# A decoder layer: the filter's shifted copies made by a skewed load, and the second addition of exponentials in the last two groups on VectorE

## The diff under test

The two DMAs of a channel that wrote shifted copies of its filter (2 x 128 x 768 and 2 x 128 x 640 values) become one that writes the unshifted row pair 128 times, 7,680 bytes each. The load then reads it with a step one value less than a row, so that partition p gets the row shifted by p; it is two DMAs in place of one. In the last two groups of a batch (g >= 6) the addition of turn 2 moves from GpSimd to VectorE, where it stands in turn 3 behind the maxima, and it counts on a semaphore of its own.

```diff
+ADD_LATE = 6
...
+        def wait_added(eng, b, g, t, pair=1):
+            if t == 2 and g >= ADD_LATE:
+                eng.wait_ge(added_late, b * 2 * (NG - ADD_LATE) + 2 * (g - ADD_LATE) + pair + 1)
+            else:
+                early = 4 * min(g, ADD_LATE) + 2 * max(g - ADD_LATE, 0)
+                eng.wait_ge(added, b * (2 * NG + 2 * ADD_LATE) + early + 2 * t - 2 + pair + 1)
...
-                    for t in (1, 2):
+                    for t in (1, 2)[:2 if g < ADD_LATE else 1]:
                         for pair in range(2):
-                            n = 4 * g + 2 * t - 2 + pair
                             pool.wait_ge(exp_done, b * 64 + 2 * (4 * g + t) + pair + 1)
                             if t == 1:
                                 pool.wait_ge(av_tick, b * 32 + 4 * g + 1)
                             else:
-                                pool.wait_ge(added, b * 32 + n - 1)
+                                wait_added(pool, b, g, 1, pair)
...
+                def add_block(g):
+                    for pair in range(2):
+                        dve.wait_ge(exp_done, b * 64 + 2 * (4 * g + 2) + pair + 1)
+                        wait_added(dve, b, g, 1, pair)
+                        heads = slice(2 * pair, 2 * pair + 2)
+                        nc.vector.tensor_tensor(base[:, g % 2, heads, :], base[:, g % 2, heads, :], block_of(g, 2)[:, heads, :],
+                                                ALU.add).then_inc(added_late, 1)
...
+                        if t == 3 and g >= ADD_LATE:
+                            add_block(g)
                         if g == NG - 1:
                             mem_mix(3, t)
...
-def copy_toeplitz(sp, k_pad, toeplitz, toe_done, h):
-    for at, width, dst in ((P, K_T * P, 0), (P + D + P, K_S * P, K_T * P)):
-        row = k_pad[h, 0, at:]
-        shifted = bass.AP(row.tensor, row.offset, [[K_W, 2], [-1, P], [1, width]])
-        sp.dma_start(toeplitz[h, :, :, dst:dst + width].rearrange("p n e -> n p e"), shifted).then_inc(toe_done[h % 4], 16)
+def copy_filter(sp, k_pad, k_rows, rows_done, h):
+    row = k_pad[h, 0, :]
+    repeated = bass.AP(row.tensor, row.offset, [[0, P], [1, 2 * K_W]])
+    sp.dma_start(k_rows[h], repeated).then_inc(rows_done[h % 4], 16)
+
+def skewed(k_rows, h, at, width):
+    row = k_rows[h, 0, at:]
+    return bass.AP(row.tensor, row.offset, [[2 * K_W - 1, P], [K_W, 2], [1, width]])
...
             def load_filter(h, q):
-                sp.wait_ge(toe_done[h % 4], 32 * (h // 4 + 1))
-                sp.dma_start(toe[:, q, :, :], toeplitz[h]).then_inc(t_in[q], 16)
+                sp.wait_ge(rows_done[h % 4], 16 * (h // 4 + 1))
+                for at, width, dst in ((P, K_T * P, 0), (P + D + P, K_S * P, K_T * P)):
+                    sp.dma_start(toe[:, q, :, dst:dst + width], skewed(k_rows, h, at, width)).then_inc(t_in[q], 16)
...
-                pe.wait_ge(t_in[q], pair_count(h, q))
+                pe.wait_ge(t_in[q], 2 * pair_count(h, q))
```

More of the change, by code:

```diff
@@ L130, with attention_phase @@
 CHUNKS = [4, 0, 1, 2, 3, 5]
-def attention_phase(nc, x, W_T, memory, memory_norm, memory_weight, k, ident, ident_in, k_pad, toeplitz, toe_done, head_sums, x1, nb):
+def attention_phase(nc, x, W_T, memory, memory_norm, memory_weight, k, ident, ident_in, k_pad, k_rows, rows_done, head_sums, x1, nb):
     with ExitStack() as ctx:
@@ L214, in attention_phase @@
         added = sem("a_added")
+        added_late = sem("a_added_late")
         oT_done = sem("a_oT_done")
@@ L380, in batch @@
                     if not has_next and 2 <= g < 2 + TOE_AHEAD:
-                        copy_toeplitz(sp, k_pad, toeplitz, toe_done, g - 2)
+                        copy_filter(sp, k_pad, k_rows, rows_done, g - 2)
                 turn_sums(b * NG + NG - 1, b * FILLS + AT["sums", NG - 1])
@@ L576, in summed @@
                         if not first:
-                            pe.wait_ge(added, b * 32 + 4 * g + 4)
+                            wait_added(pe, b, g, 2)
                         for j in range(4):
@@ L693, in batch @@
                                 act.wait_ge(av_tick, b * 32 + 4 * (back // 3) + back % 3 + 2)
-                                act.wait_ge(added, b * 32 + 4 * (back // 3) + 2 * (back % 3) + 2)
+                                if back >= 0:
+                                    wait_added(act, b, back // 3, back % 3 + 1)
+                                else:
+                                    wait_added(act, b - 1, NG - 1, back % 3 + 1)
                         for pair in range(2):
@@ L908, with conv_phase @@
 W_ORDER = [4, 5, 6, 7, 0, 1, 2, 3]
-def conv_phase(nc, x1, ctx_in, ctx_T, k_pad, toeplitz, toe_done, skip, ident, group_in, x2, absmax, moments, weight_T, weight_scale, w_hi, w_lo, nh):
+def conv_phase(nc, x1, ctx_in, ctx_T, k_pad, k_rows, rows_done, skip, ident, group_in, x2, absmax, moments, weight_T, weight_scale, w_hi, w_lo, nh):
     NL = D // P
@@ L1068, in channel @@
                 if h + TOE_AHEAD < nh:
-                    copy_toeplitz(sp, k_pad, toeplitz, toe_done, h + TOE_AHEAD)
+                    copy_filter(sp, k_pad, k_rows, rows_done, h + TOE_AHEAD)
                 if not has_next:
@@ L1723, in decoder_layer @@
     k_pad = nc.dram_tensor("filter_halves", [NHC, 2, K_W], F16).ap()
-    toeplitz = nc.dram_tensor("toeplitz_halves", [NHC, P, 2, (K_T + K_S) * P], F16).ap()
+    k_rows = nc.dram_tensor("filter_rows", [NHC, P, 2 * K_W], F16).ap()
     with (
[L1726 to L1729, removed]
+        nc.semaphore("rows_done0") as rows_done0,
+        nc.semaphore("rows_done1") as rows_done1,
+        nc.semaphore("rows_done2") as rows_done2,
+        nc.semaphore("rows_done3") as rows_done3,
         nc.sbuf_tensor("ident", [P, P], F32) as ident,
     ):
-        toe_done = [toe_done0, toe_done1, toe_done2, toe_done3]
-        attention_phase(nc, x, W_T, memory, memory_norm, memory_weight, k, ident, ident_in, k_pad, toeplitz, toe_done, head_sums, x1, B)
+        rows_done = [rows_done0, rows_done1, rows_done2, rows_done3]
+        attention_phase(nc, x, W_T, memory, memory_norm, memory_weight, k, ident, ident_in, k_pad, k_rows, rows_done, head_sums, x1, B)
         with (
@@ L1739, in decoder_layer @@
         ):
-            conv_phase(nc, x1, context, context_T, k_pad, toeplitz, toe_done, skip, ident, group, x2, absmax, moments, weight, weight_scale,
+            conv_phase(nc, x1, context, context_T, k_pad, k_rows, rows_done, skip, ident, group, x2, absmax, moments, weight, weight_scale,
                        w_hi, w_lo, NHC)
```

## The computation

```python
x = x + attn(layernorm(x), Wq, Wk, Wv, memory, memory_norm, memory_weight)
x = x + conv(layernorm(x), k, bias=fside_S2_0, x1=ctx_2048, x2=ctx_2048, num_heads=8)
x = x + ffn(layernorm(x), weight, weight_scale, bias)

# attn: 32 query heads of 32 columns, 8 key heads
scores = einsum('bsqhd,bthd->bqhst', qh, kh) / sqrt(32)
a_dot  = einsum('bqhst,bthd->bsqhd', softmax(scores), vh)
sigma  = elu(q.reshape(b, s, 4, 256))
a_mem  = sigma @ memory / (sigma @ memory_norm)
out    = a_dot * (1 - w) + a_mem * w              # w = sigmoid(memory_weight)

# conv: a causal convolution over L = 1024 columns, one filter k[h] for each of 64 channels h
kv  = vr[:, :, :, None, :] * x2r[:, :, None, :, :]
y   = irfft(rfft(kv, n=2L) * rfft(k, n=2L))[..., :L] + kv * skip
out = einsum('bhijl,bhil->bhjl', y, x1r)

# ffn: x is rounded to fp8 by one scale for the whole tensor, then out = x_q @ w.T + bias
```

## Where the time went without the edit

| | |
|---|---|
| median of three runs | 6607.71 us (6604.26 to 6612.19) |
| the profiled execution | 6610.6 us, span 6608.7 us |
| TensorE (PE) busy | 6349.4 us, 96% |
| VectorE (DVE) busy | 5241.7 us, 79% |
| GpSimd (POOL) busy | 3704.6 us, 56% |
| ScalarE (ACT) busy | 2926.2 us, 44% |
| DMA, mean over the span | 80 GB/s |

### Its profile

One profiled execution on the slowest core, in us unless ns is written; L12 is line 12 of the kernel. 1 busy time (PEld: TensorE's weight loads), 2 busy tenths in 40 slices (PEclk: granted clock), 3 DMA queues, 4 the chain that ended last, 5 costly groups with the idle time before them and its releaser, 6 DMA issues. The chain is left out here.

```text
span 6608.7 us, 98868 instructions
## 1 busy us (share of the span) xinstructions
PE 6349.4 (96%) x33540; PEld 2802.4 (42%) x33540; DVE 5241.7 (79%) x6957; ACT 2926.2 (44%) x3826; POOL 3704.6 (56%) x2011
## 2 busy tenths in 40 slices
PE   6999999999999999998799999999999999999899
PEld 3433344433334443333244444444444444444344
DVE  6666776666777666675599999999999999998787
ACT  3444544444444444443454444444444444444111
POOL 2565555555555556553466766766666666666000
PEclk9999999999999999999899999999999999999999
DMA  4222222322222232222222222222222222222677
GB/s 128 71 66 61 51 68 69 73 68 63 57 62 67 70 73 65 61 42 53 71 73 87 80 71 86 81 72 85 81 74 83 81 76 81 82 79 70 159 183 174
DMA packets 698905, 528.38 MB, mean 80 GB/s; under 512 B 497456, under 2 KB 598320, under 8 KB 698480
## 3 DMA queue, kind: packets, MB, share of 16 engines
q1 hardware_dynamic: 698480, 522.47, 29.7%
HBM read 306.35 MB, written 148.34 MB: 69 GB/s over the span
## 5 line engine op out<-in xcount | busy, mean ns | idle before, releaser
L1114 POOL TENSOR_TENSOR c_z<-c_z 128x1024 f32<-128x1024 f32 (+1 forms) x512 | 1096.5, 2142 | 845.5 <-DVE c_z L1389 825.1
L440 POOL TENSOR_TENSOR a_base<-a_base,a_probs 128x1024 f32<-128x1024 f32 x512 | 1209.9, 2397 | 631.6 <-PE a_ps L568 556.7
L775 DVE TENSOR_REDUCE a_max<-a_ps 128x1 f32<-128x512 f32 x2048 | 1320.0, 684 | 190.8 <-PE a_ps L480 187.7
L1177 PE MATMUL c_y<-c_u_hi,c_toe 128*128 128x512 f16 x3584 | 1359.7, 379 | 7.0 <-DVE c_z L1389 4.7
L1178 PE MATMUL c_y<-c_u_lo,c_toe 128*128 128x512 f16 x3584 | 1359.6, 379 | 0.0
L1179 PE MATMUL c_y<-c_u_hi,c_toe 128*128 128x512 f16 x3584 | 1359.4, 379 | 0.0
L697 ACT ACTIVATE a_probs<-a_score 128x1024 f32<-128x1024 f32 x768 | 771.3, 1023 | 533.3 <-PE a_score L556 470.4
L1389 DVE TENSOR_TENSOR c_z<-c_y,c_cT 128x512 f32<-128x512 f32 x1024 | 679.6, 682 | 178.1 <-PE c_y L1179 173.3
L1268 ACT ACTIVATE c_u_hi<-c_u 128x1024 f16<-128x1024 f32 x512 | 539.9, 1054 | 600.8 <-DVE c_u L1363 591.4
L1381 DVE TENSOR_TENSOR c_u_lo<-c_u,c_u_hi 128x1024 f16<-128x1024 f32 x512 | 761.0, 1496 | 3.0 <-ACT c_u_hi L1268 3.0
L480 PE MATMUL a_ps<-a_ks,a_qs 96*128 96x512 f16 x2048 | 748.6, 383 | 3.3 <-DVE a_max L775 1.1
(11 more groups left out here) (158 smaller groups left out, 9491.2 us busy)
## 6 DMA issues: line engine op xcount, KB each, us to landing
c_toe<-toeplitz_halves SPq DMA_DIRECT2D x64, 704.0 KB, 5.6
a_xin<-in_x SPq DMA_DIRECT2D x64, 512.0 KB, 4.7
a_xres<-in_x SPq DMA_DIRECT2D x32, 1024.0 KB, 5.9
a_qs<-a_qk_hi SPq DMA_DIRECT2D x512, 64.0 KB, 2.0
x_rows<-a_xres SPq DMA_DIRECT2D x32, 1024.0 KB, 4.4
c_xr<-x_rows SPq DMA_DIRECT2D x64, 512.0 KB, 7.0
c_cT<-in_ctx_T SPq DMA_DIRECT2D x64, 512.0 KB, 3.7
c_cr<-in_ctx SPq DMA_DIRECT2D x64, 512.0 KB, 5.1
```

The costliest lines, as they stand in the source:

```text
L440: nc.gpsimd.tensor_tensor(base[:, g % 2, heads, :], base[:, g % 2, heads, :], block_of(g, t)[:, heads, :], ALU.add).then_inc(added, 1)
L775: nc.vector.reduce_max(maxima[:, g % 2, chunk, c:c + 1], bank[:, :], AX_X).then_inc(freed, 1)
L1114: nc.gpsimd.tensor_tensor(zz[:, :, 0:width], zz[:, :, 0:width], zz[:, :, width:2 * width], ALU.add).then_inc(tree_step, 1)
L1177: nc.tensor.matmul(out[:, :], w_hi, hi[:, cols], start=first, stop=False, skip_group_check=True)
```

## On the chip

Faster: a run takes 0.61% less time than it did.

The kernel took 6569.9 us (median of four runs, 6566.97 to 6571.29) against 6609.95 us before (four runs, 6604.26 to 6614.39). The ratio is 0.9939, with a 95% interval of 0.9922 to 0.9957: 40 us, or 0.6%, faster. The forecast was 6568.

The account below looks back on a forecast made before the run. TensorE, busy 96% of the span, was taken to bound both big phases. Waits 31 us, clock 5 and additions 5, less 1 for the convolution's first load, gave 40 us less: 6568 us, range 6553 to 6586.

Parts of the forecast that it names:

- two engines did the old copy: Attention's last batch: two of sixteen DMA engines carry the old copy, about 14 us; all share the new, 4 to 8 us.
- the waits would shrink from 11.3 to about 1 us each: Last attention batch: TensorE's three waits for the row of maxima, behind filter copies, nearly vanish, saving 3 x 10.3 = 31 us.
- some 5 us of half clock behind these waits: Last attention batch: TensorE restarts at half clock for 3 to 4 us after each long wait; about 5 us come back.
- the first filter load of the convolution might cost 1 us: Convolution phase: copies and skewed loads gain nothing there, and the first load may cost 1 us.
- the additions would be worth 5 us: Attention batches: additions moved from GpSimd to VectorE were counted as 5 us of gain.
- TensorE's wait of 0.6 us per batch: Attention, each of 16 batches: TensorE's wait for GpSimd's additions into a_base goes away, up to 9.6 us.
- VectorE might hold up GpSimd: Attention's late groups: VectorE stretches GpSimd's additions, 16 x 1.2 = 19 us, or 39 us in both groups; slower kernel 0.03.
- all this adds up to 40 us: Whole kernel: 31 + 5 + 5 - 1 = 40 us gained, 6568 us; faster 0.93, same 0.04, slower 0.03.

## Looking back

### Why the prediction was right

**The main cause.** The change made the kernel 40 us faster (6609.95 to 6569.9 us, ratio 0.9939 with an interval of 0.9922 to 0.9957) because the filter's copy, which stands ahead of a small urgent load in the same DMA queue three times in the last attention batch, now runs on all DMA engines and no longer on two, and so is over in 3.5 us and not 15.4. With the filter part alone the kernel had the same ratio, 0.9939, and with the additions alone 0.9996. The three groups of heads that carry a copy shrank from 81.7 to 42.9 us, which is 38.8.

**That two engines did the old copy, since its outermost dimension was 2.** Right. While the first old copy's packets ran, for 15.4 us where 14 were reckoned with, the engines were 0.13 busy at 47 GB/s, with two packets under way at a time on average, and while the first new one's ran 0.88 busy at 280 GB/s, with some 13. With the new copy's dimensions swapped, so that 2 is outermost, they were 0.13 busy at 52 GB/s again, TensorE waited three times for up to 16.4 us, and the kernel took 6626.8 us, more than before the change. The swap also halves the packets to 3,840 bytes, but one packet moved at 23 to 26 GB/s at every length from 1,280 to 7,680 bytes. In the Trainium skill, the page "DMA: Bandwidth & Descriptors", section "Why a DMA increments its semaphore by 16 and not by 1", says that the number of engines is the largest, up to 16, that divides the slowest dimension larger than one of both access patterns. By that rule 2 gives two engines and 128 gives sixteen; the traces agree, 2/16 being 0.125 against the 0.13 and 0.14 seen, and 0.88 of sixteen engines being about fourteen.

**That the waits would shrink from 11.3 to about 1 us each.** Nearly right. They vanished: the three new copies of 983 KB that stand ahead of such a load land 5.8 to 6.1 us after their issue, where 4 to 8 us were forecast, the small load behind lands at latest after 5.7 us where it took up to 14.6, and TensorE has other work for that long. The step gave 34.0 us in place of 31.

**That some 5 us of half clock behind these waits would come back.** Right: of the 38.8 us, 34.0 are the waits, and 4.8 are left. Before the change TensorE's granted clock was 0.51 for about 3.4 us after each of the three waits, which costs 3 x 1.7 = 5.1 us.

**That the first filter load of the convolution might cost 1 us.** It did not. TensorE's wait at the start of that phase is 24.6 us against 24.7, and the longest landing of a filter load is 14.3 us against 14.6.

**That the additions would be worth 5 us.** This term was mis-sized: they were worth nothing. The whole time can't tell, since alone they moved it by 3 us with an interval that holds both zero and 5; but GpSimd's rstd of the last batch, a mark of how far the kernel has come, stands at 2790.91 us with the additions alone and at 2791.04 before. The prediction reasoned that TensorE's wait of 0.6 us per batch would go, which is true: a batch at full clock takes 193.5 us in place of 194.3 (where the other 0.2 us comes from was not looked into). It set against this that VectorE might hold up GpSimd, and that didn't happen. Where the two met, VectorE waited: in every batch its first addition took 3.29 to 3.36 us in place of 1.22, and GpSimd's longest addition stayed at 3.58. That cost TensorE nothing: its waits for VectorE's maxima add up to 39.3 us against 39.2 before. What took the gain back was TensorE's clock, which the prediction had looked at only behind the long waits. In each batch TensorE stands still for 2.2 us in a query projection, for a maximum from VectorE; in some batches the clock is then granted at 0.5 for about 3 us, which makes the batch 1.65 us longer. Before the change that happened in 2 of 13 batches, after it in 9 of 13. Thirteen batches gained 13 x 0.83 = 10.8 us and lost 7 x 1.65 = 11.6.

**That all this adds up to 40 us.** The forecast, 6568 us, lies 2 us from the measured 6569.9, and that closeness is in part luck: the waits brought 3 us more than their term, the convolution's 1 us was not lost, and the additions brought 5 us less, so the misses nearly cancel.

**How far the clock's part is shown.** With nine matmuls whose result nobody reads put into that stand-still, all 13 batches took 193.5 us, and that mark of the last batch came at 2775.48 us in place of 2791.51. So the stand-still is what the clock falls behind, and it is not TensorE's greater load: of all kernels this one left TensorE idle least, and it had no such batch. With the same nine matmuls misplaced by one projection, the stand-still remained, and the share of slow batches was 7 of 13 with the additions on VectorE and 13 of 13 with them on GpSimd. How often the clock falls thus goes with the length of a batch at full clock (2, 9, 7 and 13 of 13 at 194.3, 193.5, 195.4 and about 196.2 us, the last worked out), in no order of more or less work. Two kernels with batches of 194.3 us had 2 each, and three with batches of 193.5 us and the stand-still had 9 each, whichever copy of the filter they had. These are counts of one profiled execution each. The Trainium skill, "TensorE: Matmul & The Clock Gate", section "Part 1: The HAM clock gate", says that the gate's activity window runs freely and does not start again with the kernel, so that the moment at which the clock changes depends on where in the window the first matmul falls. The runs fit that, but none of them moved a batch in time without changing its length; that test was not made, so why one stand-still is followed by the half clock and the next is not stays open.

### What to carry to other kernels

Look at the DMA engines' busy share while a DMA is awaited: here 0.13 meant two of sixteen, and with 128 outermost in place of 2 the bytes of a copy moved about six times as fast (280 against 47 GB/s). A background transfer matters by what stands behind it in its queue, here three loads of 4 KB. And a gain of some tenths of a microsecond per iteration can be taken back by TensorE's clock, so compare iterations at full clock and count the others before judging.

### What the runs showed that was not expected

- A stand-still of TensorE of only 2.2 us is enough for a granted clock of 0.5 behind it, but not each time: from 2 to 13 of 13 batches in kernels whose batches differ in length.
- Nine matmuls whose result nobody reads, put into that stand-still, made the attention phase 16 us shorter. In the whole time the gain was less and is not shown: the ratio to the kernel before was 0.9919 (0.9902 to 0.9935), against 0.9939 (0.9922 to 0.9957) without them.
- Where a VectorE addition of 128x1024 f32 started while one of GpSimd was under way, GpSimd kept its time (2.35 us against a median of 2.36), and VectorE's grew from 1.22 to 3.36 us.
